# The query projection of a set-up stage: plain fp32 operands in place of high and low parts

### Which function is being tuned?

```python
def _layernorm(x, axis=-1, eps=1e-05):
    m = jnp.mean(x, axis=axis, keepdims=True)
    v = jnp.var(x, axis=axis, keepdims=True)
    return (x - m) / jnp.sqrt(v + eps)

# _L0_xattn_ref(_layernorm(x), ctx_1024, ...), x is 16 x 64 x 512, HIDDEN is 512
q = (xq @ Wq.T).reshape(B, SQ, NUM_HEADS, HEAD_DIM)
kv = (xkv @ Wkv.T).reshape(B, SKV, 2, NUM_HEADS, HEAD_DIM)
k, v = (kv[:, :, 0], kv[:, :, 1])
att = jax.nn.softmax(jnp.einsum('bxhd,byhd->bhxy', q, k) * scale, axis=-1)
```

### What was edited?

The pieces of Wq and of the tokens are copied once each, by ScalarE, to plain fp32 tiles, and VectorE makes no low part of them. Each accumulation step is one matmul of the fp32 tiles. A semaphore of its own counts these copies, and the banks' reuse waits for it there.

```diff
--- before.py
+++ after.py
@@ -89,12 +89,10 @@
 
         wkv = sb("wkv", [P, 2 * DC, D])
         wq = sb("wq", [P, DC, D])
-        wq_hi = sb("wq_hi", [P, DC, D], F32R)
-        wq_lo = sb("wq_lo", [P, DC, D], F32R)
+        wqT = sb("wqT", [P, DC, D])
         xs = sb("xs", [P, TT, D])
         xn = sb("xn", [P, TT, D])
-        xn_hi = sb("xn_hi", [P, DC, NT], F32R)
-        xn_lo = sb("xn_lo", [P, DC, NT], F32R)
+        xnT = sb("xnT", [P, DC, NT])
         qT = sb("qT", [P, G, NT])
         stats = sb("stats", [P, TT, 6])
         mv = sb("mv", [P, TT, 2])
@@ -108,11 +106,19 @@
         id_zero, xn_ready, chain = sem("id_zero"), sem("xn_ready"), sem("chain")
         zeros_ready, zeros_out = sem("zeros_ready"), sem("zeros_out")
         turned, hi_done, lo_done, q_done, qT_done = sem("turned"), sem("hi_done"), sem("lo_done"), sem("q_done"), sem("qT_done")
+        whole_done = sem("whole_done")
         block = ctx.enter_context(nc.Block())
 
-        PIECE = [(wkv, i, wkv_hi, wkv_lo, i) for i in range(DC)] + [(wq, i, wq_hi, wq_lo, i) for i in range(DC)]
-        PIECE += [(xn, i, xn_hi, xn_lo, i) for i in range(TT)] + [(wkv, i, wkv_hi, wkv_lo, i) for i in range(DC, 2 * DC)]
+        PIECE = [(wkv, i, wkv_hi, wkv_lo, i) for i in range(DC)] + [(wq, i, wqT, None, i) for i in range(DC)]
+        PIECE += [(xn, i, xnT, None, i) for i in range(TT)] + [(wkv, i, wkv_hi, wkv_lo, i) for i in range(DC, 2 * DC)]
         Q0, X0, V0 = DC, 2 * DC, 2 * DC + TT
+
+        def emptied(engine, i):
+
+            if Q0 <= i < V0:
+                engine.wait_ge(whole_done, i - Q0 + 1)
+            else:
+                engine.wait_ge(lo_done, i + 1 if i < Q0 else i + 1 - (V0 - Q0))
 
         @block.sync
         def _(sp):
@@ -170,7 +176,7 @@
                 elif i == V0:
                     pe.wait_ge(wv_in, 16)
                 if i >= 4:
-                    pe.wait_ge(lo_done, i - 3)
+                    emptied(pe, i - 4)
                 src, row = PIECE[i][0:2]
                 for c in range(DC):
                     mm = pe.transpose(ps[i % 4][:, c * P:(c + 1) * P], src[:, row, c * P:(c + 1) * P], ident[:, :])
@@ -180,7 +186,7 @@
             for i in range(X0 + 4):
                 turn(i)
             for n in range(2):
-                pe.wait_ge(lo_done, X0 + 4 * n + 4)
+                emptied(pe, X0 + 4 * n + 3)
                 for g in range(G):
                     k = n * G + g
                     if k == 2:
@@ -191,10 +197,7 @@
                     out = ps[4 + k % 4][:, :]
                     for c in range(DC):
                         w = (slice(None), c, slice(g * P, (g + 1) * P))
-                        x_hi, x_lo = (part[:, c, n * 512:(n + 1) * 512] for part in (xn_hi, xn_lo))
-                        pe.matmul(out, wq_hi[w], x_hi, start=(c == 0), stop=False)
-                        pe.matmul(out, wq_hi[w], x_lo, start=False, stop=False)
-                        mm = pe.matmul(out, wq_lo[w], x_hi, start=False, stop=(c == DC - 1))
+                        mm = pe.matmul(out, wqT[w], xnT[:, c, n * 512:(n + 1) * 512], start=(c == 0), stop=(c == DC - 1))
                     mm.then_inc(q_done, 1)
             for i in range(V0, len(PIECE)):
                 turn(i)
@@ -210,12 +213,12 @@
         def _(act):
             for i in range(len(PIECE)):
                 act.wait_ge(turned, i + 1)
-                act.activation(split_at(PIECE[i][2], i), quarter(i), ACT.Copy).then_inc(hi_done, 1)
+                act.activation(split_at(PIECE[i][2], i), quarter(i), ACT.Copy).then_inc(whole_done if Q0 <= i < V0 else hi_done, 1)
 
         @block.vector
         def _(dve):
             def low(i):
-                dve.wait_ge(hi_done, i + 1)
+                dve.wait_ge(hi_done, i + 1 if i < Q0 else i + 1 - (V0 - Q0))
                 dve.tensor_tensor(split_at(PIECE[i][3], i), quarter(i), split_at(PIECE[i][2], i).bitcast(F32), ALU.subtract).then_inc(lo_done, 1)
 
             def norm_stats(n):
@@ -238,14 +241,9 @@
             for i in range(Q0):
                 low(i)
             normalise(0)
-            for i in range(Q0, X0 + 4):
-                low(i)
             norm_stats(1)
             normalise(1)
             for k in range(2 * G):
-                if k == 2:
-                    for i in range(X0 + 4, V0):
-                        low(i)
                 dve.wait_ge(q_done, k + 1)
                 n, g = divmod(k, G)
                 dve.tensor_scalar(qT[:, g, n * 512:(n + 1) * 512], ps[4 + k % 4][:, :], float(HD) ** -0.5, None, ALU.mult).then_inc(qT_done, 1)
```

### What did one profiled run look like?

The page is one execution under the profiler, slowest core; times in us unless marked ns, Lnnn a source line. Parts: engine busy times, 40 slices in busy tenths (PEclk is TensorE's granted clock), DMA queues, the critical chain, the costliest instruction groups (busy, mean ns, idle before and its releaser), DMA issues. The chain is left out here.

```text
span 2591.1 us, 38287 instructions
## 1 busy us (share of the span) xinstructions
PE 2345.0 (91%) x15164; PEld 2105.5 (81%) x15164; DVE 1514.0 (58%) x2607; ACT 1276.7 (49%) x2902; POOL 502.0 (19%) x489
## 2 busy tenths in 40 slices
PE   7999999999999999999999999999999575699995
PEld 6988888888888898989888888888888363699995
DVE  5464646555565646464646465655656377477775
ACT  2363646455554646363637464655556220454442
POOL 2001011120202020201010101102020263444443
PEclk9999999999999999999999999999999796799998
DMA  5101111020202010202020110101020420566663
GB/s 197 38 8 52 29 32 36 25 44 17 44 17 52 9 52 9 60 2 58 8 53 11 50 35 25 43 18 44 17 52 1 138 90 1 183 220 205 214 208 120
DMA packets 105581, 163.00 MB, mean 63 GB/s; under 512 B 24641, under 2 KB 35393, under 8 KB 105297
## 3 DMA queue, kind: packets, MB, share of 16 engines
q1 hardware_dynamic: 101328, 149.82, 19.8%
q0 software_dynamic: 4096, 11.02, 1.6%
HBM read 145.02 MB, written 15.79 MB: 62 GB/s over the span
## 5 line engine op out<-in xcount | busy, mean ns | idle before, releaser
L625 DVE TENSOR_TENSOR k<-s_ps,k 64x512 fp32r<-64x512 f32 (+1 forms) x384 | 273.3, 712 | 373.1 <-ACT k L551 367.0
L416 PE MATMUL s_ps<-cT_hi,wkv_hi 128*128 128x256 f32 (+1 forms) x1536 | 448.4, 292 | 9.7 <-DVE cT_lo L620 9.7
L417 PE MATMUL s_ps<-cT_lo,wkv_hi 128*128 128x256 f32 (+1 forms) x1536 | 441.2, 287 | 0.0
L418 PE MATMUL s_ps<-cT_hi,wkv_lo 128*128 128x256 f32 (+1 forms) x1536 | 440.5, 287 | 0.0
L551 ACT ACTIVATE k<-s_ps 64x512 fp32r<-64x512 f32 (+1 forms) x384 | 235.1, 612 | 408.6 <-PE s_ps L418 404.0
L652 DVE TENSOR_TENSOR v<-ve_ps,v 128x512 fp32r<-128x512 f32 (+1 forms) x208 | 143.8, 691 | 336.0 <-ACT v L588 336.0
L416 PE MATMUL ve_ps<-wkv_hi,cT_hi 128*128 128x512 f32 (+1 forms) x832 | 336.1, 404 | 0.0
L417 PE MATMUL ve_ps<-wkv_lo,cT_hi 128*128 128x512 f32 (+1 forms) x832 | 327.8, 394 | 0.0
L418 PE MATMUL ve_ps<-wkv_hi,cT_lo 128*128 128x512 f32 (+1 forms) x832 | 327.3, 393 | 0.0
L556 ACT ACTIVATE e<-s_ps,neg_max 128x406 f32<-128x406 f32 (+1 forms) x512 | 299.7, 595 | 48.4 <-DVE neg_max L632 46.0
L358 POOL TENSOR_TENSOR o<-q 128x64 f32<-128x64 f32 x128 | 41.0, 320 | 1417.3 <-ACT q L568 1417.3
(11 more groups left out here) (201 smaller groups left out, 4478.3 us busy)
## 6 DMA issues: line engine op xcount, KB each, us to landing
w<-in_L_ffn_W_dram SPq DMA_DIRECT2D x64, 1024.0 KB, 5.2
ring<-in_ctx_dram SPq DMA_DIRECT2D x96, 512.0 KB, 8.3
q<-q_dram POOLq DMA_DIRECT2D x64, 64.0 KB, 6.1
o_dram<-o SPq DMA_DIRECT2D x64, 64.0 KB, 1.7
ob<-o_dram SPq DMA_DIRECT2D x16, 256.0 KB, 3.1
disp<-zeros SPq DMA_DIRECT2D x1, 2560.0 KB, 16.7
xin<-disp SPq DMA_DIRECT2D x8, 320.0 KB, 5.9
eout<-y POOLq DMA_DIRECT2D x8, 320.0 KB, 3.1
```

The lines of the kernel that those rows point to most:

```text
L416: pe.matmul(out, w_hi, m_hi, start=first, stop=False)
L417: pe.matmul(out, w_hi, m_lo, start=False, stop=False)
L418: return pe.matmul(out, w_lo, m_hi, start=False, stop=last)
L625: dve.tensor_tensor(k_at(c, half, sub, 1), k_view(c, half, sub), k_at(c, half, sub, 0).bitcast(F32), ALU.subtract).then_inc(k_lo_done, 1)
```

### How fast was the old version?

| | before |
|---|---|
| time, median of 3 runs | 2590.79 us (2589.45 to 2590.85) |
| profiled execution: its time / its span | 2592.74 us / 2591.1 us |
| PE busy over the span | 2345.0 us, 91% |
| DVE busy | 1514.0 us, 58% |
| ACT busy | 1276.7 us, 49% |
| mean granted TensorE clock | 0.971 |
| first matmul of the setup's query projection | 22.39 us |
| last set of setup transposes starts | 46.06 us |
| first TensorE work of the attention | 50.29 us |

### Did it help?

The kernel needs nearly the same time, 0.17% more.

The changed kernel took 2593.69 us (median of 18 runs, 2588.71 to 2595.36) where the kernel before took 2589.39 us beside it (18 runs, 2585.50 to 2592.26). That is 4.3 us more, a ratio of 1.0017 with a 95% interval of 1.0010 to 1.0024.

The account below looks back on a forecast made before the run. TensorE was taken to set the pace in the set-up's product stretch: 5.5 us more for products less 1.9 us for an earlier start, 3.6 us, added to 2590.8 us gave 2594.4 us, between 2591.0 and 2598.0 us.

Parts of the forecast that it names:

- The sum: Whole kernel: 5.5 us more for products less 1.9 us for an earlier first product, 3.6 us longer, an increase of 0.14%.
- the products: Set-up's product stretch: 32 fp32 products become 64 instructions spaced by about 0.43 us, 27.5 us instead of 22.0.
- The tail: Set-up's fp32r products: instructions of 389 ns are spaced by 0.229 us, so 0.16 us of each overlaps the next.
- The term that was mis-sized: Start of the set-up's products: without low parts to wait for, the first starts near 20.5 us, 1.9 us earlier.
- A wrong reason within that term: First 16 token transposes: waiting for VectorE's low parts stretches them to 2.72 us; unhindered they take 1.91 us.
- What gave nothing: Rest of the set-up: VectorE's other saved subtractions lie beside a busy TensorE and give nothing.
- One for one: Set-up's end: attention cannot start before it, so whatever the product stretch gains or loses moves the end.
- The clock: Attention's start: the clock granted to TensorE may fall differently, worth a few us either way.
- The rival: Set-up's products: mean spacing of 0.46 us makes 29.4 us, kernel 2596.3 us; slower by over 0.2% had chance 0.27.

### Why was the prediction right, but for one term?

**The cause.** The kernel became 4.3 us slower (2589.39 to 2593.69 us) because the query projection's plain fp32 products cost TensorE more than the three fp32r products that they replace: 32 products are 64 matmul instructions spaced by 0.431 us, 27.6 us, where 96 instructions spaced by 0.229 us took 22.0 us. TensorE is the engine that the whole stretch waits for. With the same single copies but three fp32r products per step, the kernel took 2588.11 us (before, beside it: 2589.00 us) and the stretch 22.0 us again; with the fp32 products but the low parts still made and waited for, it took 2595.61 us.

**The sum.** The forecast was 5.5 us more for the products less 1.9 us for the dropped low parts, 3.6 us. The medians have 4.3 us; in the two profiles the products cost 5.6 us more and the first product starts 1.3 us earlier. The forecast time of 2594.4 us is only 0.7 us off partly by luck: it was counted from 2590.8 us, the median of three runs, and 18 runs put the kernel before at 2589.4 us. That start was 1.4 us too high, and the forecast change 0.7 us too small.

**Passes, not instructions, count.** The forecast priced the fp32 products at 27.5 us, by the mixer's 592 ns instructions less the 0.16 us tail that the set-up's fp32r ones show. The trace has 27.58 us. The change replaces three products by one and still costs more, since one product is 0.862 us and the three together 0.687 us. The Trainium skill, in "FP8 and Floating Point Precision", section "TensorE Precision Notes", says that true fp32 takes four passes through the array (high and low parts of either operand, all four combinations). The trace agrees in size, though it shows two instructions per product and no single passes: 0.862 / 4 is 0.216 us per pass of 512 columns, beside 0.229 us for one fp32r product. The old scheme leaves out the low by low product.

**The tail.** The spacing was worked out from durations, by taking off a part that overlaps the next instruction. The Trainium skill, in "TensorE: Matmul & The Clock Gate", section "Single matmul latency", gives (398 + N) / 2.4 ns for a single bf16 matmul of N columns at full clock, so by an estimate 379 ns at 512 columns. The fp32r rows of this case are close to it, with a median of 389 ns, while their measured spacing is 0.229 us.

**The term that was mis-sized.** The forecast let the dropped low parts bring the first product forward by 1.9 us, from 22.39 to 20.5 us. The two profiles show 1.26 us (21.13 us). It took the first token transposes to begin at 17.93 us, as before; they began at 18.32, since nearly all of the Wq transposes in front of them ran at 421 ns. And it put one ScalarE copy of 0.60 us behind the last transpose, but four copies ran back to back from 19.02 us for 2.06 us, to 21.08 us, 0.85 us after the transposes. This is ScalarE's row of the changed kernel's timeline:

```profile
19.02 2.06 ACT L216 ACTIVATE xnT<-set 128x512 f32<-128x512 f32 x4
```

**A wrong reason within that term.** The forecast said that VectorE's emptying of the banks stretched the first 16 token transposes to 2.72 us and that 1.91 us is their time unhindered. But the profile of before shows no pause of TensorE among them; the transposes themselves ran slower. Before, then after (ns, min/median/max):

```profile
L176 PE MATMUL set<-ident,xn x16: 272/314/417, 17.9 to 20.4; 128*128 128x128 f32 x16
```

```profile
L182 PE MATMUL set<-ident,xn x16: 272/272/273, 18.3 to 20.0; 128*128 128x128 f32 x16
```

So of the 1.26 us, 0.83 are the pause before the first product (1.73 us, now 0.90), and the rest is pace: transposes that took 0.81 us less and began 0.39 us later. What the low parts are worth at equal pace can be estimated from VectorE's rows before the change:

```profile
16.60 2.04 DVE L219 TENSOR_TENSOR wq_lo<-set,wq_hi 128x512 fp32r<-128x512 f32 x3
18.80 0.69 DVE L219 TENSOR_TENSOR wq_lo<-set,wq_hi 128x512 fp32r<-128x512 f32 x1 [0.16 <-ACT wq_hi L213]
19.66 2.67 DVE L219 TENSOR_TENSOR xn_lo<-set,xn_hi 128x512 fp32r<-128x512 f32 x4 [0.16 <-ACT xn_hi L213]
```

Eight such subtractions without a gap, from 16.60 us, end at about 22.0 us, so quicker transposes would hardly have moved the first product before the change. The changed kernel has it 2.81 us after the start of the token transposes, which is 20.7 us if they start at 17.93. The difference, about 1.3 us, is an estimate. The times of whole kernels do not narrow it: dropping the low parts was worth 0.9 us with fp32r products (2589.00 against 2588.11 us) and 1.9 us with fp32 products (2595.61 against 2593.69 us), and in the profile behind the 2595.61 us the token transposes had a median of 422 ns.

**What gave nothing.** VectorE's busy time fell from 1514.0 to 1505.7 us. From the Wq transposes on, TensorE waited for VectorE's low parts only once in the set-up, in the pause ahead of the first product; in the second half of the tokens it went from transposes to products without a wait, before and after.

**One for one.** The forecast said that this stretch moves the end. The delay was 4.39 us at the last transposes of the set-up, 4.39 us at the attention's first work, 4.3 us at its last matmuls, and 4.3 us in the medians. With a single fp32r product per step the last transposes started 15.5 us earlier, the attention 13.1 us earlier and the kernel took 11.0 us less (interval 7.5 to 15.5 us): 2.3 us went to stores of q that then set the set-up's end, and where the other 2.1 us went is not shown.

**The clock.** The forecast allowed a few us for the level granted when the attention starts. It hardly moved the sum. Rows of 1 us show where the half level (0.50, 1.2 GHz) set in and ended, before and then after (us, length, TensorE busy and instructions, granted clock, DMA share, GB/s):

```profile
50.00:51.00 1.00, 0.71 (x4) 0.65 0.00 0
57.00:58.00 1.00, 1.00 (x10) 0.94 0.02 4
```

```profile
55.00:56.00 1.00, 0.81 (x8) 0.80 0.00 0
62.00:63.00 1.00, 1.00 (x10) 0.79 0.00 0
```

Both stretches fell after TensorE's pause at the change of blocks. The first 8 transposes of the attention took 1.13 us after the change and 1.97 us before, so its first product with the K weights started only 3.8 us later (57.48 against 53.67); the half level then ended later too, and the first matmuls on av_ps started 4.5 us later (142.1 against 137.6).

**The rival.** A mean spacing of 0.46 us, from slower first instructions of each accumulation or from weight loads, would have given 2596.3 us. The mean spacing was 0.431 us, and the slowest instruction had 697 ns where the median is 592, so neither took place to a degree that counts.

### What carries over to other kernels?

Count what the array streams, not the matmuls in the source: here a plain fp32 product costs 0.862 us per 512 columns and three fp32r products 0.687 us, so where TensorE sets the pace a switch to plain fp32 pays only if the copies and subtractions for the parts hold TensorE up by more than the difference. Look for that hold-up in TensorE's idle time before the first product, not in VectorE's busy time, and subtract what the remaining copies will still hold up (1.7 us here, of which 0.9 stayed). Before calling a group of instructions stretched by a wait, look for the wait and at the duration of each instruction: here there was no wait, and about half of the 16 transposes took 417 ns in place of 272. Where a product of the same type runs elsewhere in the kernel, its median less the overlapped tail prices the new one to within 0.1 us in 27.

### What did the runs show of the hardware that was not expected?

The clock column can read 1.00 at the start of a trace while the array works at half the pace. Rows of 1 us of the changed kernel between 15 and 18 us, TensorE alone (length, busy and instructions, granted clock, DMA share, GB/s):

```profile
15.00:16.00 1.00, 0.90 (x4) 1.00 1.06 389
16.00:17.00 1.00, 1.00 (x7) 1.00 1.06 389
17.00:18.00 1.00, 1.00 (x7) 1.00 1.06 389
```

They read 1.00 while the transposes take 421 ns. The kernel before has 0.50 in such a row, with as many transposes in it, of 417 ns each:

```profile
17.00:18.00 1.00, 1.00 (x7) 0.50 1.05 387
18.00:19.00 1.00, 1.00 (x7) 0.50 1.05 387
```

The pace is the same: seven transposes fall wholly or partly into each row. So the array most likely ran at the half level in both, and only one record says so. From 18 us on a row of the changed kernel holds 11 or 12, of 272 ns each. How long this slow start lasts differs between the profiles: until about 18 us in the changed kernel, and until about 21 us in the one with fp32 products and low parts. That kernel and the kernel before have the same order and waits up to the first product, and it started at 23.34 us in one and at 22.39 us in the other, a difference nearly as large as the one that was to be read from the two profiles.
